# A transformer tower on one core: the order of the first batch's small TensorE jobs, and class numbers in half-wide matmuls

### What does this kernel compute?

```python
h = tok(x, W)                                  # rfft of 16-long patches, times W.T: (8, 1024, 64)
h = concatenate([cls_tok, h], axis=1)          # (8, 1025, 64)
e = layernorm(h)
# attention: P = exp(W - max) * M, M = tril, 0 where W == 0; A = P / (sum P + 1e-9)
h = h + A @ (e @ WV.T)                         # W = (e @ WQ.T) @ (e @ WK.T).T / 8
h = h + ffn(layernorm(h))                      # 8 experts, each feature's weights from the mean over images
```

### What was edited?

Three edits. In TensorE's eighth tile the turn of the third image (`z_turn(2)`) stands ahead of the tile's transposes instead of behind them, and ScalarE's list has the copy to `H` ahead of the exponential of the second batch's first tile. Embedding piece 6 moves from the sixth tile (t = 5) to the fifth (t = 4), which then has pieces 5 and 6. The class numbers of images 0 and 1 (`sr_turn`) are made by the existing helper `by_halves`, in two matmuls of 64 output rows instead of one of 128.

```diff
@@ ScalarE, first_batch
                     if t < NT - 1:
                         expo(0, 0, t + 1)
                     else:
+                        h_copy(2)
                         expo(1, 1, 0)
-                        h_copy(2)
@@ TensorE, sr_turn
             def sr_turn(b, q, late=0):
                 pe.wait_ge(pt_done, at(NCH * (b - 1) + 4 + 2 * late))
                 for i in range(QG):
-                    ins = pe.matmul(PTp[1][:, 384 + 4 * i:388 + 4 * i], eT[q][:, 128 * i:128 * i + 128], agT[:, :], **ON)
+                    ins = by_halves(PTp[1], 384 + 4 * i, eT[q][:, 128 * i:128 * i + 128], agT[:, :])
                 ins.then_inc(sr_ready, 1)
@@ TensorE, first_batch
                     if t >= NT - 2:
                         score(1, 1, t - (NT - 2))
+                    if t == 7:
+                        z_turn(2)
                     p_turn(0, t, 1)
                     if t == 6:
                         o_group(0, 0)
-                    for n in ((), (0, 1), (2, 3), (4,), (5,), (6,), (7,), ())[t]:
+                    for n in ((), (0, 1), (2, 3), (4,), (5, 6), (), (7,), ())[t]:
                         y_piece(2, 0, n)
-                    if t == 7:
-                        z_turn(2)
```

### What does the profiler show before the change?

How to read it: one execution, slowest core, us unless ns; L and a number is a source line. 1 busy time by engine, 2 the same in 40 slices (tenths; PEclk the granted TensorE clock), 3 DMA queues, 4 the chain that set the end, 5 groups by cost and what they waited for, 6 DMA issues and landing times.

```text
span 360.1 us, 8733 instructions
## 1 busy us (share of the span) xinstructions
PE 338.6 (94%) x3080; PEld 160.5 (45%) x3080; DVE 262.5 (73%) x583; ACT 196.0 (54%) x404; POOL 131.1 (36%) x202
## 2 busy tenths in 40 slices
PE   4789999999999999999999999899999999999984
PEld 3565435445445445445445645444444423333331
DVE  3221966879989978998988998977845566766662
ACT  0224647557657657558558578766783433345310
POOL 7051120644553553563563563644617400000000
PEclk9999999999999999999999999999999999999999
DMA  6999670911900900910000000000000011110012
GB/s 159 218 219 207 123 139 2 209 26 31 206 1 20 215 1 0 209 24 0 0 3 3 0 2 0 3 0 2 3 3 0 2 31 31 31 30 19 14 31 58
DMA packets 28993, 20.47 MB, mean 57 GB/s; under 512 B 12280, under 2 KB 28832, under 8 KB 28960
## 3 DMA queue, kind: packets, MB, share of 16 engines
q1 hardware_dynamic: 28352, 19.91, 27.5%
q10 hardware_dynamic: 608, 0.12, 0.2%
HBM read 17.93 MB, written 2.10 MB: 56 GB/s over the span
## 4 chain that ended last, share of the span: by engine, by line
PE 85%; DVE 4%; ACT 3%; issue 3%; DMA 2%; ACTq 1%; POOL 1%; DVEq 0%; POOLq 0%
PE Sp L1440 15%; PE PTB L1452 8%; PE MM L1495 8%; PE PTB L1704 7%; PE MM L1726 7%; PE MM L1362 6%; PE Sp L1588 6%; PE MM L1365 5%; PE MM L1424 2%; DMA c0B<-in_cls_tok_dram 2%; PE MM L1339 2%; PE MM L1343 2%; PE PTB L1411 1%; PE Sp L1754 1%; PE PTB L1463 1%
## 5 line engine op out<-in xcount | busy, mean ns | idle before, releaser
L1440 PE MATMUL Sp<-eT,G 64*64 64x512 f32 x512 | 63.3, 600 | 0.7 <-issue 0.6
L596 ACT ACTIVATE PT<-PTB 128x512 f32<-128x512 f32 (+3 forms) x88 | 38.7, 485 | 40.9 <-PE PTB L1452 38.2
L452 POOL TENSOR_SCALAR_AFFINE_SELECT EP<-EP 128x128 f32<-128x128 f32 x64 | 24.9, 390 | 94.2 <-ACT EP L659 86.4
L965 DVE TENSOR_SCALAR_CACHE_REDUCE EP<-Sp,sr 128x1024 f32<-128x1024 f32 x32 | 40.3, 1279 | 6.3 <-PE Sp L1440 6.0
L965 DVE TENSOR_SCALAR_CACHE_REDUCE SN<-Sp,sr 128x1024 f32<-128x1024 f32 x32 | 39.9, 1278 | 2.6 <-PE Sp L1440 2.6
L1440 PEld LDWEIGHTS Sp<-eT,G 64*64 64x64 f32 x512 | 17.2, 132 | 32.3 <-issue 31.6
L975 DVE SCALAR_TENSOR_TENSOR SN<-SN,EP 128x384 f32<-128x384 f32 (+7 forms) x32 | 27.4, 855 | 3.9 <-ACT EP L666 2.6
L1495 PE MATMUL MM<-PT,e 128*64 128x512 f32 (+3 forms) x168 | 30.1, 494 | 0.0
L1260 DVE SCALAR_TENSOR_TENSOR EP<-PTB,negc,PTd 128x512 f32<-128x512 f32 x28 | 19.7, 746 | 13.6 <-PE PTB L1704 13.6
L1588 PE MATMUL Sp<-E2T,W1f 64*64 64x512 f32 x224 | 28.4, 597 | 0.0
L666 ACT ACTIVATE EP<-SN,negm 128x256 f32<-128x256 f32 (+6 forms) x31 | 23.3, 752 | 0.0
(11 more groups left out here) (341 smaller groups left out, 668.7 us busy)
## 6 DMA issues: line engine op xcount, KB each, us to landing
XW<-in_x_dram SPq DMA_DIRECT2D x6, 1024.0 KB, 10.9
X<-in_x_dram SPq DMA_DIRECT2D x6, 1024.0 KB, 9.7
out_dram<-xc SPq DMA_DIRECT2D x8, 256.0 KB, 3.6
XW<-in_x_dram SPq DMA_DIRECT2D x2, 576.0 KB, 7.6
X<-in_x_dram SPq DMA_DIRECT2D x2, 576.0 KB, 14.5
XW<-in_x_dram SPq DMA_DIRECT2D x2, 448.0 KB, 11.3
X<-in_x_dram SPq DMA_DIRECT2D x2, 448.0 KB, 13.4
EP<-in_L_tok_W_dram SPq DMA_DIRECT2D x2, 144.0 KB, 2.8
```

The lines of the kernel that those rows point to most:

```text
L452: pool.affine_select(out=blk_, in_=blk_, compare_op=ALU.is_ge, fill=0.0, base=0, pattern=[[-1, 128]], channel_multiplier=1).then_inc(tri_d ...
L596: return act.activation(dst, src, ACT.Copy)
L965: dve.tensor_scalar(W4[p % 4], Sp[p % 2][:, :], -SCALE, sr[q][:, place(t), 0:1], ALU.mult, ALU.min, accum_out=negm[q][:, t:t + 1]).then_in ...
L1440: ins = pe.matmul(Sp[p % 2][64 * s:64 * s + 64, CH * c:CH * c + CH], G[q][rows, 128 * t + 64 * s:128 * t + 64 * s + 64], eT[q][rows, :], **ON)
```

### How long did it take before?

| | |
|---|---|
| time, median of 3 runs | 365.2 us (362.4 to 366.95) |
| the profiled execution | 361.91 us |
| its span | 360.1 us |
| granted TensorE clock | 1.0 of full speed |
| TensorE matmul busy | 338.6 us (94%) |
| VectorE busy | 262.5 us (73%) |
| ScalarE busy | 196.0 us (54%) |
| GpSimd busy | 131.1 us (36%) |
| chain that ended last | PE 85%, DVE 4%, ACT 3%, issue 3%, DMA 2% |

### What did the forecast say?

TensorE was taken as the bound; 0.8 us (piece), 0.8 us (class numbers) and -0.2 to 0.5 us (new order) sum to 1.4 to 2.1 us, taking 365.2 us to 363.5 us, range 360.0 to 366.6 us.

### Did it help?

Change in run time: -0.43%.

| | before | after |
|---|---|---|
| time, median of 22 runs each | 362.73 us (361.28 to 367.26) | 361.28 us (360.62 to 367.07) |
| the profiled execution | 361.91 us | 361.03 us |
| its span | 360.1 us | 359.2 us |
| TensorE matmul busy | 338.6 us (94%) | 338.9 us (94%) |

The ratio is 0.9957, with a 95% interval of 0.9936 to 0.9978: about 1.6 us faster, between 0.8 and 2.3 us. It goes by the fast runs alone; the quotient of the two medians is 0.9960.

A forecast was written before the change was run, and what follows sets the result against it.

The forecast's parts named there:

- The moved piece: First batch, TensorE's 0.77 us idle before G: embedding piece 6 fills it, G some 0.15 us later, gain about 0.8 us.
- Class numbers in halves: Before the first scores and in the sixth tile: half-wide matmuls save about 0.4 us each time, together 0.8 us.
- The wait for the copy of H: Eighth tile: TensorE's 0.78 us wait for the copy of H goes, as the copy runs under the eight transposes.
- The later exponential: Second batch's first tile: exponential about 1.5 us later against the scores; new mask wait 0.3 to 1.0 us on TensorE.
- The way to slower that the prediction named: Second batch: GpSimd's chain and the mask slip the full 1.5 us, delay runs through its masks, ending about 366.5 us.
- The sum: Whole change: gains of 1.4 to 2.1 us together, most of it kept because TensorE stays the bound behind it.

### Why was the prediction right on the time and wrong on one of its terms?

The kernel became 0.43% faster (medians 362.73 and 361.28 us, ratio 0.9957, interval 0.9936 to 0.9978), and the main cause is two TensorE jobs at places where TensorE sets the time. Measured from the first image's first scores to the second batch's first long product, the two together took 1.55 us away (36.54 to 34.99 us in a run with both and without the new order); the half-wide class numbers alone took 0.75 us, which leaves 0.80 us for the moved embedding piece. The third part, the new order around the turn of the third image, gave 0.51 us back (34.99 to 35.50 us).

- **The moved piece: right in its sum.** The forecast was about 0.8 us: TensorE idled 0.77 us ahead of G, the second image's product from which its scores are made, for a copy of ScalarE; a second piece there would delay G by some 0.15 us, and the piece taken from the sixth tile would give 0.95 us back. G started 19.32 us behind the first scores in place of 19.73 us, which is the 0.41 us that the first class numbers gave; the second piece did not delay it at all. In the sixth tile the piece had taken 0.85 us (56.32 to 57.17 us), and 0.80 us stayed as gain. The delay and the gift were each put some 0.1 us too high, and the two misses cancel.
- **Class numbers in halves: right.** The forecast was 0.8 us for two groups, by comparing eight full-width passes (1.06 us) with sixteen half-wide ones of the same helper (0.69 us). Measured were 0.42 and 0.34 us, 0.75 us in all, with nothing lost behind them.
- **The wait for the copy of H: right.** TensorE waited 0.78 us until ScalarE had copied the third image's embedding to `H` and so emptied the bank for the next one. With the turn ahead of the transposes, the copy ran under them and that wait went. TensorE was then 2.38 us ahead, 0.84 us more than just before it.
- **The later exponential: right in kind, wrong in size. This is the term that failed.** The prediction saw that the exponential of the second image's first tile would stand behind the copy of H, that GpSimd's chain (the triangle of that tile, four products and adds, and the next tile's triangle, on which VectorE's mask waits) would start about when it did before, and that TensorE would wait for the mask at its end. It put that wait at 0.3 to 1.0 us, and the whole order between a cost of 0.2 us and a gain of 0.5 us. The wait was 1.13 us, the loss at that place 1.34 us, and the order cost 0.51 us. Alone in the kernel before it cost 0.50 us as well (36.54 to 37.04 us); the timed ratio of that run, 0.9995 (0.9964 to 1.0026), is too wide to show it.
- **Why the term was too small.** The prediction gave no working for the 0.3 to 1.0 us, and its own terms ask for more. They put TensorE 1.6 + 0.78 = 2.4 us ahead with the chain where it was. In the kernel before the mask ended at 67.84 us and TensorE came to the second image's transposes at 68.87 us, 1.03 us behind it; of 2.4 us that leaves about 1.35 us to lose, an estimate. Measured, TensorE came 2.39 us sooner and the mask ended 0.04 us later, both counted from the first scores.
- **Nor did the chain get shorter.** Its last triangle fell from 0.75 to 0.29 us, but an add of the chain rose from 0.73 to 1.16 us, beside VectorE's centring of the third image (0.69 us, 65.42 to 66.11). The chain took 4.43 us before (62.96 to 67.39) and 4.40 us after (63.22 to 67.62), and 4.40 to 4.44 us in the four other kernels that were run. One of its instructions meets the centring in each.
- **That the order of ScalarE's two lines is the cause** was shown by turning those two lines round and leaving all else of the change: the mask's wait on TensorE was gone, the wait for H stayed away, and the stretch from the scores behind G to the first long product fell from 15.12 to 13.76 us. That kernel took 360.44 us (ratio to before 0.9935, 0.9905 to 0.9965). That the chain would end late whatever starts it is refuted by the same run: started 1.6 us sooner, it ended sooner.
- **The way to slower that the prediction named** was a mask late by the full 1.5 us, and the delay running on through the second batch. The order does start the chain 1.6 us later (28.60 to 30.21 us behind the first scores with the other two edits, 30.15 to 31.74 us without them), but those two edits start it as much sooner, and from the first long product to the end of the pair loop nothing more was lost (1.04 and 1.09 us ahead).
- **The sum.** Forecast were 1.4 to 2.1 us. The timed gain is 0.8 to 2.3 us and holds that range, but the trace, which is finer, shows 1.04 us at the first long product and 1.09 us at the end of the pair loop, below its lower end. The terms that were right gave 1.55 us, and the order lowered that to 1.04 us. That the measured 361.28 us lies in the forecast range of 360.0 to 366.6 us says little of the terms: the range is four times as wide as the gain, and the kernel before was itself 2.5 us faster in 22 runs than in the three that the forecast started from.

Of the Trainium skill, "SBUF — State Buffer", section "Who interferes with whom", says that a VectorE instruction with two SBUF inputs and a GpSimd instruction that reads SBUF exclude each other, and that the one that starts first holds the shared port to its end. By that rule the add at 65.54 us would wait for the centring that began at 65.42 us and ended at 66.11 us, and with its own 0.73 us end at about 66.8 us, an estimate; the trace agrees, with 66.70 us. By the same rule the first mask after the change, begun at 63.54 us, would wait for GpSimd's product of 63.48 to 64.09 us; it took 0.69 us, against 0.29 us before.

### What carries over to other kernels?

Before a short copy is moved ahead of another line in an engine's list, ask what that line starts on a third engine: here the end of a wait gained 0.84 us and cost 1.34 us, because a late exponential of 0.39 us heads a GpSimd chain of 4.4 us. A line that fits into the idle time before the copy should stay ahead of it; the copy then loses nothing. And before a wait is put into a sum, work out its size from rows: how much sooner the waiting engine will come (here 2.4 us), less the room by which the other was ahead of it (1.03 us).

### What did the runs show of the hardware?

In the class numbers, sixteen weight loads of 64 columns with four moving columns each went by in 0.56 us (35 ns each), and eight of 128 columns in 0.98 and 0.91 us (122 and 114 ns each), so two halves, one for output rows 0 to 63 and one for 64 to 127, cost 70 ns where one whole costs 114 to 122 ns. The Trainium skill, "TensorEngine Tiling (Array Packing)", section "Key Properties", states that different tiles can load weights and multiply in parallel; the trace agrees with it as far as these numbers go, and no run here tests that this is the cause.

In one profiled execution, that of the kernel with the exponential ahead of the copy again, TensorE's granted clock fell with only one wait, of 0.69 us, in the 9 us ahead of it. Windows of that run: us, then busy time and count of each engine, granted clock, DMA share, GB/s.

```profile
30.00:33.00 3.00, 2.45 (x20) 1.61 (x24) 0.00 (x0) 1.63 (x4) 0.00 (x0) 1.00 1.12 213
33.00:36.00 3.00, 3.00 (x28) 1.29 (x28) 0.09 (x1) 0.86 (x5) 0.00 (x0) 0.51 1.27 196
36.00:40.00 4.00, 4.00 (x22) 1.67 (x16) 2.87 (x7) 0.40 (x1) 0.29 (x1) 0.52 0.52 88
```

In the 3 us before, TensorE was busy for 2.45 us, as in the kernel before (2.49 us, whose clock stayed at 1.00); then it ran at 0.51 and 0.52, the 1.2 GHz level of its two, for some 7 us, though busy throughout. From the first scores to G it took 55.35 - 32.85 = 22.50 us in place of 19.32 us in the changed kernel. That execution took 362.73 us, 2.3 us above the median of its kernel. Its granted clock over the whole span was 0.990; three of the twelve runs of this kernel show that value, at 362.73 to 363.56 us, and the nine others, at 0.996 to 1.000, took 359.25 to 360.93 us. What made the clock fall there stays open.
